# Tiles fetched row by row, from one per round to three per two rounds (layer 1) and four per two rounds (layer 2)

## The chip, the cores and the metric

The kernel runs on one core of a Trainium2 chip. The metric is device time in microseconds (us), the median of several executions; lower is better. A core has a matrix engine (TensorE, PE in the profile), a vector engine (VectorE, DVE), a scalar engine (ScalarE, ACT), GpSimd (POOL) and SyncE (SP). Each runs its own list of instructions in order, and they wait for each other through semaphores. Transfers run on 16 DMA engines; here SP, ACT and POOL issue them. PEq, ACTq, SPq and POOLq are the sequencers that feed the engines, and PEld is the loading of PE's weights.

## The reference

Two layers of a graph network with 12,500 nodes and 200,000 edges, a residual and a layer norm. The edges are sorted by destination.

```python
def _gin_agg(h, src, dst, eps, n_nodes):
    agg = jax.ops.segment_sum(h[src], dst, num_segments=n_nodes)
    return (1.0 + eps) * h + agg

h = _gin_agg(x, src, dst, eps1, n)            # 256 features
h = jax.nn.relu(h @ W1a + b1a)                # 256 -> 512
h = jax.nn.relu(h @ W1b + b1b)                # 512 -> 512
h = _gin_agg(h, src, dst, eps2, n)            # 512 features
h = jax.nn.relu(h @ W2a + b2a)                # 512 -> 512
out = h @ W2b + b2b                           # 512 -> 256
return _layernorm(x + out, axis=-1)
```

`h[src]` reads 200,000 rows from memory, of 1 KB in layer 1 (`x`) and of 2 KB in layer 2 (`hidden`).

## The kernel before

**Tiling.** The sorted edges are cut into 112 windows of 14 tiles of 128 edges (`TILES`, `N_WIN`). Four windows (`WINS`) are a round, 28 rounds (`ROUNDS`) a layer, two windows a half round. A window's edges end in at most 128 neighbouring nodes, from a base node (`base_i`).

**A tile's way.** POOL gathers the 128 source rows of a tile into `rows` with one indirect DMA (`gather_window`, L506), by the indices in `src_idx`. `rows` is a ring of four windows in layer 1 and of two in layer 2; before POOL writes into a group of tiles again it waits until PE has summed it (`groups_summed`, L504). DVE makes a 128 x 128 matrix of ones and zeros from the destinations (`onehot`, L906). PE multiplies the two and sums the window in `sum_ps` (`sum_part`, L618). Two tiles of a window go through a high and a low part instead, made by ACT (`split_high`, L753, L756) and DVE (L995, from ACT's copy), and are multiplied in L631 and, for the tile that the next window shares, L604. DVE adds the window's own rows (`own`) and gives `z` (L954).

**A half round's way.** PE transposes `z` (L648), ACT copies (`zT` in layer 1, `hT` with its relu in layer 2, L767), PE makes the products (L659, L684). In layer 1 ACT copies the result to `staged`, and SP stores it to `hidden`. In layer 2 DVE adds the residual `x` (`resid`, L968), ACT and DVE normalise (`std` L786, `staged` L790), and SP stores to `out`. PE and ACT run the half round of the round before between the sums of the present windows. Layer 2 begins when all of `hidden` is stored.

**The fetched tile.** In the 26 steady rounds of a layer (all but the first and the last, `STEADY`) tile 11 of window 3 (`FETCH_T`, `FETCH_J`) is not gathered by POOL. SP loads its 128 source numbers (`fetch_idx`, L404), DVE multiplies them by the length of a row (`fetch_at`), and SP and ACT fetch the rows one by one into `fetched`: a load of up to 20 addresses into registers (TENSOR_LOAD, L321), then a DMA of one row for each (L331). SP fetches 80 rows in four bursts of 20 (`SP_CHUNKS`), ACT 48 in bursts of 8, 16, 8 and 16 (`ACT_CHUNKS`). PE's matmul for that tile waits for the rows in `sum_part` (`fetch_landed`).

**Order on the queues.** SP's round (`round_steps`): indices of windows 2 and 3, burst 0, wait for `z` of the round before (`z_done`), own rows, store of window 0, residual rows, burst 1, store 1, list of the next tile, indices of windows 0 and 1 of the next round, burst 2, store 2, burst 3, store 3. The indices of a window (`src_idx`, `dst_idx`, L341, L345) are loaded window by window; each waits until the window of the round before is summed (L380). Node numbers are loaded into registers before each use (`node_regs`). ACT's half round (`half_steps`) in layer 2: copies of the transposes, `split_high`, burst, normalise, `split_high`, burst.

Of the kernel before, what the change touches and what calls it, by code (L numbers as in the profile page):

```python
# [39 lines left out]
P = 128  # L40
# [28 lines left out]
SP_ROWS = sum(SP_CHUNKS)  # L69
EARLY = 4  # L70
# [19 lines left out]
def build(nc, x, src, dst, src_tiles, dst_tiles, w1a, b1a, w1b, b1b, w2a, b2a, w2b, b2b, eps1, eps2, out):  # L90
    ctx = ExitStack()
    with ctx:
# [17 lines left out]
        fetched = sb("fetched", [P, F_HID])  # L110
        fetch_idx = sb("fetch_idx", [1, P], I32)
        fetch_at = sb("fetch_at", [1, P], I32)
        high = sb("high", [P, 2, SPLIT_T * F_HID], F32R)
        low = sb("low", [P, 2, SPLIT_T * F_HID], F32R)
        src_idx = sb("src_idx", [P, WINS, TILES], I32)
        dst_idx = sb("dst_idx", [P, WINS, 1 + TILES], I32)
# [76 lines left out]
        src_loaded = [sem(f"src_loaded{j}") for j in range(WINS)]  # L193
        dst_loaded = [sem(f"dst_loaded{j}") for j in range(WINS)]
# [3 lines left out]
        fetch_idx_in = sem("fetch_idx_in")  # L198
        fetch_at_ready = sem("fetch_at_ready")
        fetch_landed = [sem(f"fetch_landed{k}") for k in range(P // ROWS_SEM)]  # L200
# [90 lines left out]
        FIRST, STEADY, LAST = range(3)  # L291

        def gathered(kind, j, t):

            if kind == LAST and j == WINS - 1:
                return t < LAST_TILES
            return not (kind == STEADY and j == FETCH_J and t == FETCH_T)

        def gathers_in(layer, kind, slot, to=WINS):
            return sum(slot_of(layer, j, t) == slot and gathered(kind, j, t) for j in range(to) for t in range(TILES))  # L300

        def gathers_to(layer, r, kind, j, t):

            slot, r0 = slot_of(layer, j, t), layer * ROUNDS
            count = layer * (gathers_in(0, FIRST, slot) + (ROUNDS - 2) * gathers_in(0, STEADY, slot)
                             + gathers_in(0, LAST, slot)) + gathers_in(layer, kind, slot, j + 1)
            if kind != FIRST:
                count += gathers_in(layer, FIRST, slot) + (r - r0 - 1) * gathers_in(layer, STEADY, slot)
            return 16 * count

        def fetches_to(r, layer):
            return r - 2 * layer
# [11 lines left out]
        def fetch_rows(eng, kind, p0, n, layer):  # L324

            row = F_TAB[layer] * 4
            flat = table[layer].bitcast(U8).rearrange("n f -> (n f)")
            starts = load_regs(kind, fetch_at[0:1, p0:p0 + n], (N_NODES - 1) * row,
                               "each row's DMA checks its own address in the table")
            for p, at in enumerate(starts, start=p0):  # L330
                eng.dma_start(fetched[p:p + 1, 0:F_TAB[layer]].bitcast(U8),  # L331
                              flat[bass.ds(at, row)].rearrange("(o b) -> o b", o=1)
                              ).then_inc(fetch_landed[p // ROWS_SEM], 16)

# [3 lines left out]
        def _(sp):  # L338
            def load_src(w, j):

                sp.dma_start(src_idx[:, j, :], src_tiles[:, bass.ds(w * TILES, TILES)]).then_inc(src_loaded[j], 16)  # L341

            def load_dst(w, j):

                sp.dma_start(dst_idx[:, j, :], dst_tiles[:, bass.ds(w * TILES, 1 + TILES)]).then_inc(dst_loaded[j], 16)  # L345
# [3 lines left out]
            for j in range(EARLY):  # L349
                load_src(j, j)  # L350
# [4 lines left out]
            with nc.allow_non_contiguous_dma(reason="one node of each window"):  # L355
# [4 lines left out]
                         .rearrange("(w s) -> w s", s=SPACING)[:, 0:P]).then_inc(cuts_in, 16)  # L360
            general = load_flag(sp)
# [5 lines left out]
            def load_nodes(tile, F, tab, v, windows, layer, loaded):  # L367

                for j, node in zip(windows, node_regs(v + windows[0] - layer * N_WIN, len(windows))):
# [5 lines left out]
            def round_loads(r, layer, first_round, windows=range(WINS)):  # L375
                for j in windows:
                    if not (layer == 0 and first_round):

                        sp.wait_ge(groups_summed, groups_after((r - 1) * WINS + j))
                        sp.nop(nofuse=True)  # L380
                    if not (layer == 0 and first_round and j < EARLY):
                        load_src(r * WINS + j - layer * N_WIN, j)
                    load_dst(r * WINS + j - layer * N_WIN, j)

            def own_load(r, layer):
                with sp.If(general):
                    load_nodes(own, F_TAB[layer], base_table[layer], r * WINS, range(WINS), layer, own_loaded)
                with sp.Else():
                    load_nodes(own, F_TAB[layer], table[layer], r * WINS, range(WINS), layer, own_loaded)

            def store_windows(q, windows, layer):

                done, to = (b_read, hidden) if layer == 0 else (staged_done, out)
                for j, node in zip(windows, node_regs(q * WINS + windows[0] - layer * N_WIN, len(windows))):
# [6 lines left out]
            def load_fetch_idx(r, layer):  # L401

                at = ((r * WINS + FETCH_J - layer * N_WIN) * TILES + FETCH_T) * P
                sp.dma_start(fetch_idx[:, :], src[bass.ds(at, P)].rearrange("(a b) -> a b", a=1)).then_inc(fetch_idx_in, 16)  # L404

            for layer in range(2):
                F = F_TAB[layer]
                r0 = layer * ROUNDS
                round_loads(r0, layer, True)
                if layer:  # L410
                    store_windows(ROUNDS - 1, range(WINS), 0)
# [29 lines left out]
                own_load(r0, layer)  # L441
                if layer:
                    load_nodes(resid, F_OUT, x, r0 * WINS, (0, 1), layer, resid_loaded)

                load_fetch_idx(r0 + 1, layer)
                round_loads(r0 + 1, layer, False, (0, 1))

                def fetch_chunk(n):
                    fetch_rows(sp, mybir.EngineType.SP, sum(SP_CHUNKS[:n]), SP_CHUNKS[n], layer)

                def round_steps(r, next_fetch=False, last=False):
                    round_loads(r, layer, False, (2, 3))
                    if not last:
                        sp.wait_ge(fetch_at_ready, fetches_to(r, layer))
                        sp.nop(nofuse=True)
                        fetch_chunk(0)
# [6 lines left out]
                    if not last:  # L463
                        fetch_chunk(1)
                    store_windows(r - 1, (1,), layer)
                    if next_fetch:
                        load_fetch_idx(r + 1, layer)
                    if not last:
                        round_loads(r + 1, layer, False, (0, 1))
                        fetch_chunk(2)  # L470
# [592 lines left out]
```

## Time and profile before

| | |
|---|---|
| median of 3 executions | 3927.16 us (3924.67 to 3933.33) |
| profiled execution | 3924.95 us |
| its span, first to last instruction | 3923.2 us, granted TensorE clock 0.986 |
| PE busy | 3539.7 us (90%) |
| POOL busy | 2930.8 us (75%), 3074 gathers (1537 a layer) |
| DVE, ACT busy | 1253.8 us (32%), 825.9 us (21%) |
| moved by DMA | 726.19 MB, mean 185 GB/s |

Busy time of POOL is that of its gather instructions; the pauses between them, in which its sequencer prepares the next, are not counted. Row DMAs that SP and ACT issue are not counted as busy time of an engine either, and SP has no busy time at all. The gathers of layer 1 lie between 4 and 1939 us of the span, those of layer 2 between 1971 and 3903.

### The profile page before, as it was taken

To read this page: it belongs to the slowest core of one execution; us is meant where nothing else is said; L and a number is where in the kernel's file an instruction comes from. 1 tells how busy PE (TensorE), PEld (TensorE's weight loads), DVE (VectorE), ACT (ScalarE), POOL (GpSimd) and SP (SyncE) were. 2 spreads that over 40 slices of the span, in tenths; PEclk is the share of its full clock that TensorE was granted. 3 is DMA by queue.
4 is the path that set the end of the run, shared out by engine and by line. 5 is a ranking of instruction groups with operands and counts; after the bars stand their busy time and mean duration, and the time that the engine had idled before them with its cause. 6 is when DMAs were issued, how large, how long until landed. Compare 5 with 4: busy or idle time off the path is not lost.

```text
span 3923.2 us, 60407 instructions
## 1 busy us (share of the span) xinstructions
PE 3539.7 (90%) x12080; PEld 2133.7 (54%) x12080; DVE 1253.8 (32%) x4742; ACT 825.9 (21%) x1676; POOL 2930.8 (75%) x3083
## 2 busy tenths in 40 slices
PE   5998999899999988999889999999999999999998
PEld 4776667666666666766634444444444444444444
DVE  3222222222222222222223334343333434334343
ACT  1221222222222221222212122122121212122121
POOL 7777777777777777777567777777777777777776
PEclk9999999999999999999999999999999999999999
DMA  5444444444444444444368787787878778787886
GB/s 154 135 129 133 129 131 128 128 132 128 134 128 131 128 126 134 128 134 127 106 206 253 237 254 238 242 248 236 253 238 252 237 239 250 237 253 238 247 242 203
DMA packets 359815, 726.19 MB, mean 185 GB/s; under 512 B 131686, under 2 KB 178698, under 8 KB 359780
## 3 DMA queue, kind: packets, MB, share of 16 engines
q0 software_dynamic: 196736, 604.57, 52.0%
q1 hardware_dynamic: 154322, 114.25, 9.5%
q10 hardware_dynamic: 8722, 7.00, 0.6%
q14 instruction: 25, 0.20, 0.0%
q8 instruction: 10, 0.16, 0.0%
HBM read 681.49 MB, written 44.04 MB: 185 GB/s over the span
## 4 chain that ended last, share of the span: by engine, by line
POOL 65%; issue 21%; PE 9%; DMA 2%; POOLq 1%; ACTq 1%; DVE 0%; ACT 0%; SPq 0%; DVEq 0%
POOL rows L506 65%; PE a_ps L659 3%; PE sum_ps L618 3%; PE b_ps L684 2%; DMA rows<-hidden,src_idx 1%; DMA rows<-in_x,src_idx 1%; POOLq L503 1%; DMA before_cut<-in_dst 0%; PE sum_ps L631 0%; POOLq L504 0%; PE t_ps L648 0%; ACTq L331 0%; ACT zT L764 0%; ACTq L733 0%; POOLq L553 0%
## 5 line engine op out<-in xcount | busy, mean ns | idle before, releaser
L618 PE MATMUL sum_ps<-rows,onehot 128*128 128x256 f32 (+1 forms) x5260 | 1910.2, 500 | 192.8 <-DMA rows<-hidden,src_idx 95.1
L506 POOL DMA_INDIRECT rows<-hidden,src_idx x1537 | 1463.7, 952 | 500.9 <-issue 497.6
L506 POOL DMA_INDIRECT rows<-in_x,src_idx x1537 | 1465.7, 954 | 470.5 <-issue 463.0
L618 PEld LDWEIGHTS sum_ps<-rows,onehot 128*128 128x128 f32 x5260 | 940.5, 190 | 1043.4 <-DMA rows<-hidden,src_idx 520.2
L906 DVE TENSOR_SCALAR onehot<-iota,dst_rel 128x128 fp32r<-128x128 f32 x3375 | 697.2, 299 | 8.0
L954 DVE SCALAR_TENSOR_TENSOR z<-own,own_scale,sum_ps 128x256 f32<-128x256 f32 (+1 forms) x224 | 137.5, 614 | 1506.6 <-PE sum_ps L631 1493.0
L659 PE MATMUL a_ps<-aT,w1b_s 128*128 128x256 f32 x1792 | 396.0, 379 | 0.6 <-ACT aT L773 0.6
L684 PE MATMUL b_ps<-w2a_s,hT 128*128 128x512 f32 x896 | 393.8, 592 | 0.6 <-ACT hT L773 0.6
L659 PEld LDWEIGHTS a_ps<-aT,w1b_s 128*128 128x128 f32 x1792 | 340.4, 190 | 47.2 <-ACT aT L773 1.0
L684 PEld LDWEIGHTS b_ps<-w2a_s,hT 128*128 128x128 f32 x896 | 170.2, 190 | 191.3 <-issue 187.5
L659 PE MATMUL a_ps<-zT,w1a_s 128*128 128x256 f32 x896 | 228.8, 413 | 38.5 <-ACT zT L764 38.5
L995 DVE TENSOR_TENSOR low<-rows,a_ps 128x512 fp32r<-128x512 f32 x222 | 149.9, 686 | 272.8 <-ACT a_ps L756 272.8
L767 ACT ACTIVATE hT<-t_ps,b2a_s 128x256 f32<-128x256 f32 x224 | 94.2, 471 | 666.4 <-PE t_ps L648 666.4
L753 ACT ACTIVATE high<-rows 128x512 fp32r<-128x512 f32 x333 | 206.5, 620 | 80.2 <-DMA rows<-hidden,src_idx 80.2
L684 PE MATMUL b_ps<-w2b_s,hT 128*128 128x256 f32 x896 | 223.3, 392 | 0.0
L659 PEld LDWEIGHTS a_ps<-zT,w1a_s 128*128 128x128 f32 x896 | 175.3, 206 | 84.1 <-ACT zT L764 53.1
L631 PE MATMUL sum_ps<-high,onehot 128*128 128x256 f32 (+1 forms) x444 | 215.8, 496 | 0.0
L648 PE MATMUL t_ps<-ident,z 128*128 128x128 f32 x672 | 122.2, 298 | 100.3 <-DVE z L954 80.9
L995 DVE TENSOR_TENSOR low<-rows,t_ps 128x512 fp32r<-128x512 f32 x111 | 75.9, 684 | 391.6 <-ACT t_ps L756 391.5
L684 PEld LDWEIGHTS b_ps<-w2b_s,hT 128*128 128x128 f32 x896 | 161.0, 189 | 54.5 <-issue 37.2
L968 DVE TENSOR_TENSOR staged<-b_ps,resid 128x256 f32<-128x256 f32 x112 | 47.5, 424 | 419.7 <-DMA resid<-in_x 366.0
L773 ACT ACTIVATE hT<-a_ps,b1b_s 128x256 f32<-128x256 f32 x224 | 106.3, 474 | 333.8 <-PE a_ps L659 333.8
(72 smaller groups left out, 1477.3 us busy)
## 6 DMA issues: line engine op xcount, KB each, us to landing
fetched<-in_x SPq DMA_DIRECT2D x2080, 1.0 KB
fetched<-hidden SPq DMA_DIRECT2D x2080, 2.0 KB
hidden<-staged SPq DMA_DIRECT2D x112, 256.0 KB, 2.3
own<-hidden SPq DMA_DIRECT2D x112, 256.0 KB
rows<-in_x,src_idx POOLq DMA_INDIRECT x1537, 2.8
rows<-hidden,src_idx POOLq DMA_INDIRECT x1537, 4.0
fetched<-in_x ACTq DMA_DIRECT2D x1248, 1.0 KB
fetched<-hidden ACTq DMA_DIRECT2D x1248, 2.0 KB
```

Source lines behind the costliest of these rows:

```text
L506: pool.indirect_dma_start(out=rows_at(layer, j, t, t + 1), out_offset=None, in_=table[layer][0:N_NODES, :], in_offset=bass.IndirectOffsetO ...
L618: mm = nc.tensor.matmul(into, onehot[:, j % 2, 1 + t, :].bitcast(F32), tile, start=(t == 0 and not shared), stop=(cut_short and t == LAST_ ...
L631: mm = nc.tensor.matmul(into, onehot[:, j % 2, 1 + t, :], part(tile, layer, j, t, t + 1), start=False, stop=last)
L648: mm = nc.tensor.transpose(into[:, j * P:(j + 1) * P], z[:, j0 + j, k * P:(k + 1) * P], ident[:, :])
L659: mm = nc.tensor.matmul(a_ps[:, m % 2, 0:NODES_H], w[:, k, m * P:(m + 1) * P], inT[:, k, :], start=(k == 0), stop=(k == blocks - 1))
L684: mm = nc.tensor.matmul(into, hT[:, k, j * P:(j + 1) * P], w_last[layer][:, k, :], start=(k == 0 and layer == 0), stop=(k == MB - 1))
L753: nc.scalar.activation(part(high, layer, j, t0, t1).rearrange(form, t=t1 - t0), here, ACT.Copy).then_inc(high_done, 1)
L767: nc.scalar.activation(hT[:, k, :], t_ps[:, k % 2, 0:NODES_H], ACT.Relu, bias=b2a_s[:, k:k + 1]).then_inc(t_read, 1)
L773: nc.scalar.activation(to[:, m, :], a_ps[:, m % 2, 0:NODES_H], ACT.Relu, bias=bias[:, m:m + 1]).then_inc(a_read, 1)
L906: nc.vector.tensor_scalar(onehot[:, slot, t, :], iota[:, :], dst_rel[:, slot, t:t + 1], None, ALU.is_equal).then_inc(onehot_built, 1)
L954: nc.vector.scalar_tensor_tensor(out=z[:, j, 0:F], in0=own[:, j, 0:F], scalar=own_scale[:, layer:layer + 1], in1=sum_ps[:, j % 2, 0:F], op ...
L995: nc.vector.tensor_tensor(part(low, layer, j, t0, t1).rearrange(form, t=t1 - t0), rows_at(layer, j, t0, t1).rearrange(form, t=t1 - t0), hi ...
```

## The change

The loops of all engines go over 13 pairs of rounds (`PAIRS`), an odd and an even one, instead of over 26 rounds. Fetched row by row is tile 11 of these windows: in layer 1 window 2 of the odd and windows 1 and 3 of the even round, in layer 2 windows 1 and 3 of both (`FETCHED`). Each has a buffer of its own, with its list, addresses and semaphores (`BUFFERS` = 4). Of a tile's 128 rows SP fetches 76 in layer 1 and 68 in layer 2, ACT the other 52 and 60. SP's work of a pair is cut into eight steps at multiples of four rows (`SP_STEPS`, `QUAD`), ACT's is given per half round (`ACT_QUADS`); a register load takes at most 20 addresses (`MOST_REGS`) of one tile. `STREAM` lists the order: the tiles 1, 2 (and 3) of this pair, then tile 0 of the next (`later`). The first tile 0 of a layer is fetched by SP alone (`fetch_first`).

Besides, the source and destination indices of all four windows of a round are loaded together, one round ahead, into one of two buffers; POOL waits for them once a round. SP loads the nodes of two rounds once a round (8 registers), and its step of rows stands ahead of the wait for `z`, the own rows' load right behind that wait.

```diff
-FETCH_J, FETCH_T = WINS - 1, TILES - 3
+PAIRS = (ROUNDS - 2) // 2
+FETCHED = (((ODD, 2), (EVEN, 1), (EVEN, 3)), ((ODD, 1), (ODD, 3), (EVEN, 1), (EVEN, 3)))
+FETCH_T = TILES - 3
+STREAM = (((1, 0), (2, 0), (0, 1)), ((1, 0), (2, 0), (3, 0), (0, 1)))
-ROWS_SEM = 16
-SP_CHUNKS = (20, 20, 20, 20)
-ACT_CHUNKS = (8, 16, 8, 16)
+ROWS_SEM = 32
+SP_ROWS = (76, 68)
+SP_STEPS = 8
+QUAD = 4
+ACT_QUADS = (((1, 2, 7), (1, 2, 7), (1, 2, 7), (1, 2, 6)), ((0, 5, 10),) * 4)
+MOST_REGS = 20
...
-            return not (kind == STEADY and j == FETCH_J and t == FETCH_T)
+            return not (t == FETCH_T and (kind, j) in FETCHED[layer])
...
+        def shares(layer, p0, n, lo, hi):
+            of = [(b, later, p) for b, later in STREAM[layer] for p in range(p0, p0 + n)][lo * QUAD:hi * QUAD]
...
+                sp.dma_start(src_idx[:, k, :], src_tiles[:, bass.ds(n * WINS * TILES, WINS * TILES)]
+                             ).then_inc(src_loaded[k], 16)
...
+                def round_steps(rd, ends=False):
+                    nodes = node_regs((r - 1 - r0) * WINS, 2 * WINS)
+                    if steady:
+                        fetch_step(k, rd.pair, ends)
                     sp.wait_ge(z_done, r * WINS)
                     sp.nop(nofuse=True)
-                    own_load(r, layer)
-                    store_windows(r - 1, (0,), layer)
+                    own_load(nodes[WINS:], layer)
+                    if rd.kind != LAST:
+                        load_src(r + 1 - r0, 1 - PARITY[rd.kind])
+                        load_dst(r + 1 - r0, 1 - PARITY[rd.kind])
...
+                    store_windows(r - 1, (0,), nodes[0:], layer)
                     if layer:
-                        load_nodes(resid, F_OUT, x, (r - 1) * WINS, range(2, 2 + WINS), layer, resid_loaded)
...
+                        load_nodes(resid, F_OUT, x, range(HALF, HALF + WINS), nodes[HALF:], resid_loaded)
+                    if steady:
+                        fetch_step(k + 1, rd.pair, ends)
+                    store_windows(r - 1, (1,), nodes[1:], layer)
+                    if steady:
+                        fetch_step(k + 2, rd.pair, ends)
...
+                fetch_first()
+                with sp.Fori(0, PAIRS - 1) as i:
+                    for rd in pair_rounds(layer, i):
+                        round_steps(rd)
```

POOL, layer 2, the last window of a round in the loop over rounds: first as it stood. L501 is the wait ahead of a window's first group, L503 that of the other groups, L553 the loop's end.

```order
L501 ISA
L506 DMA rows<-hidden,src_idx 128x512 x2
L503 ISA
L506 DMA rows<-hidden,src_idx 128x512 x4
L503 REGISTER_ALU
L506 DMA rows<-hidden,src_idx 128x512 x4
L503 REGISTER_ALU
L506 DMA rows<-hidden,src_idx 128x512 x3
L553 REGISTER_ALU
L553 COMPARE_AND_BRANCH
```

And in the changed kernel, window 3 of the odd round and the start of the even one:

```order
L562 ISA
L567 DMA rows<-hidden,src_idx 128x512 x2
L564 ISA
L567 DMA rows<-hidden,src_idx 128x512 x4
L564 REGISTER_ALU
L567 DMA rows<-hidden,src_idx 128x512 x4
L564 REGISTER_ALU
L567 DMA rows<-hidden,src_idx 128x512 x3
L555 ISA
L562 ISA
```

Before, only window 3 has a group of three; now windows 1 and 3 of each round have one, and L555, the wait for the source indices, stands once a round.

SP, layer 2, from the indices of window 3 to the own rows (L386 chooses between two tables for them, L454 is the wait for the addresses), as it stood:

```order
L379 ISA
L341 ISA
L341 DMA src_idx<-in_src_tiles 128x14
L345 DMA dst_idx<-in_dst_tiles 128x15
L454 REGISTER_ALU
L321 TENSOR_LOAD fetch_at
L331 DMA fetched<-hidden 1x2048 x20
L386 COMPARE_AND_BRANCH
L321 ISA
L321 TENSOR_LOAD base_i
L370 ISA
```

And in the changed kernel, from the start of the loop over pairs to the same place (L511 is the wait for `z`, L495 that for the addresses):

```order
L534 ISA
L357 TENSOR_LOAD base_i
L495 ISA
L435 ISA x2
L435 DMA fetch_idx<-in_src 1x128
L435 ISA
L435 DMA fetch_idx<-in_src 1x128
L357 TENSOR_LOAD fetch_at
L367 DMA fetched<-hidden 1x2048 x20
L357 TENSOR_LOAD fetch_at
L367 DMA fetched<-hidden 1x2048 x12
L511 ISA
```

The burst of 20 that stood there has become a step of 32 rows in two bursts, the indices are gone from ahead of it, and two lists of row numbers stand there.

ACT, layer 2, the end of a half round: behind the second `split_high` and ahead of the copies of the next transposes (L762), as it stood:

```order
L753 ACTIVATE high<-rows 128x512
L755 REGISTER_ALU
L756 ACTIVATE a_ps<-rows 128x512
L321 TENSOR_LOAD fetch_at
L331 DMA fetched<-hidden 1x2048 x16
L762 ISA
L767 ACTIVATE hT<-t_ps,b2a_s 128x256
```

And in the changed kernel (L826 for L762):

```order
L817 ACTIVATE high<-rows 128x512
L819 REGISTER_ALU
L820 ACTIVATE a_ps<-rows 128x512
L357 TENSOR_LOAD fetch_at
L367 DMA fetched<-hidden 1x2048 x20
L357 TENSOR_LOAD fetch_at
L367 DMA fetched<-hidden 1x2048 x20
L826 ISA
L831 ACTIVATE hT<-t_ps,b2a_s 128x256
```

Where one burst of 16 rows stood, there are two of 20.

## Rows read from the trace of the kernel before

**Rows 1.** The page, part 4: the chain, share of the span by engine.
```profile
POOL 65%; issue 21%; PE 9%; DMA 2%; POOLq 1%; ACTq 1%; DVE 0%; ACT 0%; SPq 0%; DVEq 0%
```

**Rows 2.** Groups by line: busy us, mean ns, then idle us before, releasers.
```profile
L506 POOL DMA_INDIRECT rows<-in_x,src_idx x1537 | 1465.7, 954 | 470.5 <-issue 463.0 <-PE sum_ps L618 4.9 <-DMA src_idx<-in_src_tiles 2.4
L506 POOL DMA_INDIRECT rows<-hidden,src_idx x1537 | 1463.7, 952 | 500.9 <-issue 497.6 <-PE sum_ps L631 3.1 <-PE sum_ps L618 0.3
```

**Rows 3.** Timeline of POOL, each layer's ends: start, length (us), [idle before].
```profile
4.48 1.16 POOL L506 DMA_INDIRECT rows<-in_x,src_idx  x1 [2.37 <-DMA src_idx<-in_src_tiles]
...
1937.44 0.95 POOL L506 DMA_INDIRECT rows<-in_x,src_idx  x1 [0.30 <-issue]
1970.99 0.94 POOL L506 DMA_INDIRECT rows<-hidden,src_idx  x1 [32.60 <-issue]
...
3902.03 0.95 POOL L506 DMA_INDIRECT rows<-hidden,src_idx  x1 [0.30 <-issue]
```

**Rows 4.** Windows, busy us: PE, PEld, DVE, ACT, POOL; clock, DMA share, GB/s.
```profile
2475.00:2544.00 69.00, 63.48 (x178) 29.67 (x177) 26.53 (x95) 14.34 (x30) 52.22 (x56) 1.00 0.80 241
```

**Rows 5.** The chain in order of time, start and length (us), layer 1.
```profile
62.25 3.72 PE a_ps L659 x16
...
93.44 3.72 PE a_ps L659 x16
```

**Rows 6.** Timeline of PE in a half round of layer 2.
```profile
2496.77 0.65 PE L648 MATMUL t_ps<-ident,z 128*128 128x128 f32 x4 [0.84 <-DVE z L954]
...
2507.42 7.03 PE L618 MATMUL sum_ps<-rows,onehot 128*128 128x512 f32 x16
...
2515.68 3.20 PE L618 MATMUL sum_ps<-rows,onehot 128*128 128x512 f32 x6
...
2528.83 0.80 PE L631 MATMUL sum_ps<-high,onehot 128*128 128x512 f32 x1
...
2531.16 0.66 PE L648 MATMUL t_ps<-ident,z 128*128 128x128 f32 x4 [0.84 <-DVE z L954]
```

**Rows 7.** Waits of SP's queue, ten rounds of layer 2: us, times, longest.
```profile
SPq L380 <- PE sum_ps L631: 199.7, 21, 13.5
```

**Rows 8.** Timeline of SP's queue in a round of layer 2.
```profile
2479.36 6.42 SPq L331 DMA_DIRECT2D fetched<-hidden  x20
...
2488.02 0.36 SPq L341 DMA_DIRECT2D src_idx<-in_src_tiles  x1
2488.47 0.38 SPq L345 DMA_DIRECT2D dst_idx<-in_dst_tiles  x1
```

**Rows 9.** Register loads in those ten rounds: ns min/median/max.
```profile
L321 SPq TENSOR_LOAD <-base_i x60: 283/466/1332, 2474.6 to 3164.8; - x60
...
L321 SPq TENSOR_LOAD <-fetch_at x40: 1197/1270/1716, 2478.1 to 3154.0; - x40
```

**Rows 10.** Timeline of ACT and its queue in a half round of layer 2.
```profile
2509.06 0.20 ACT L786 ACTIVATE std<-var_eps 128x2 f32<-128x2 f32 x1 [7.93 <-DVE var_eps L977]
...
2515.69 5.37 ACTq L331 DMA_DIRECT2D fetched<-hidden  x16
2531.64 0.84 ACT L767 ACTIVATE hT<-t_ps,b2a_s 128x256 f32<-128x256 f32 x2 [16.21 <-PE t_ps L648]
```

**Rows 11.** DMA, same rounds: packets, MB, share of engines; us to landing.
```profile
q0 software_dynamic: 43939, 144.01, 69.2%
q1 hardware_dynamic: 30307, 23.01, 10.7%
q10 hardware_dynamic: 960, 0.98, 0.5%
...
rows<-hidden,src_idx POOLq DMA_INDIRECT x550, 4.0
...
resid<-in_x SPq DMA_DIRECT2D x40, 128.0 KB, 5.5
```

**Rows 12.** Groups by line, as rows 2: matmuls on the fetched tiles.
```profile
L618 PE MATMUL sum_ps<-fetched,onehot 128*128 128x256 f32 (+1 forms) x104 | 46.2, 529 | 9.6 <-DMA fetched<-in_x 9.6
```

More of the change, by code:

```diff
@@ L440, in _ @@
                     sp.nop()
-                own_load(r0, layer)
+                nodes = node_regs(0, WINS)
+                own_load(nodes, layer)
+                for b in range(len(FETCHED[layer])):
+                    load_fetch_idx(b, 0, layer)
                 if layer:
[L443 to L456, printed above, removed]
+                    load_nodes(resid, F_OUT, x, (0, 1), nodes[:HALF], resid_loaded)
+                    load_src(1, 1)
+                    load_dst(1, 1)
+                def fetch_first():
+                    sp.wait_ge(fetch_at_ready, starts_to(layer, 0, 0))
+                    sp.nop(nofuse=True)
+                    for p0 in range(0, P, MOST_REGS):
+                        fetch_rows(sp, mybir.EngineType.SP, 0, p0, min(MOST_REGS, P - p0), layer)
@@ L823, in _, with round_halves @@
+                    if steady:
+                        fetch_chunk(2, q, rd.pair, ends)
+                def round_halves(rd, ends=False):
+                    half_steps(2 * rd.r - 1, 2, rd, rd.r - 1, ends)
+                    half_steps(2 * rd.r, 0, rd, rd.r, ends)
+                first, last = first_round(layer), last_round(layer)
                 for j in range(HALF):
-                    split_high(j, first, FIRST)
+                    split_high(j, first)
                 if layer == 0:
@@ L834, in _ @@
+                with act.Fori(0, PAIRS - 1) as i:
+                    for rd in pair_rounds(layer, i):
+                        round_halves(rd)
+                for rd in pair_rounds(layer, PAIRS - 1):
+                    round_halves(rd, ends=True)
+                round_halves(last)
+                h = 2 * last.r + 1
                 copy_transposes(h)
@@ new lines, in round_sums @@
+                def round_sums(rd, ends=True):
+                    r = rd.r
+                    for j in range(WINS):
+                        result = None
+                        if j == 0:
+                            result = (2 * r - 1, 2, r - 1, resid_batches(r))
+                        elif j == HALF:
+                            result = (2 * r, 0, r, resid_batches(r))
+                        sums(rd, j, result=result)
+                        if (rd.kind, j) in FETCHED[layer] and not ends:
+                            fetch_start(FETCHED[layer].index((rd.kind, j)), rd.pair + 1)
@@ new lines, in _ @@
+                first, last = first_round(layer), last_round(layer)
+                for b in range(len(FETCHED[layer])):
+                    fetch_start(b, 0)
+                for j in range(WINS):
+                    sums(first, j, reused=(layer == 1),
+                         result=(2 * first.r, 0, first.r, resid_batches(first.r)) if j == HALF else None)
+                with dve.Fori(0, PAIRS - 1) as i:
+                    for rd in pair_rounds(layer, i):
+                        round_sums(rd, ends=False)
```

363 lines of the change are left out of this document (198 added, 165 removed).

## The prediction

> **What bounds the kernel now.** First the page's chain of the work that ended last: 65% of the span lie on POOL and 21% are "issue", time in which an engine waits for nothing that the profile shows [rows 1]. Next the groups of instructions by line: a gather is 0.95 us and has 0.30 us of pause ahead of it, whether it brings rows of 1 KB (layer 1) or 2 KB (layer 2); that pause is the "issue" of the chain; PE ended 4.9 us of them in layer 1 and 3.4 us in layer 2 [rows 2]. So POOL gathers at an even pace and is almost never held up. The pace, from the first and the last start of each layer in POOL's timeline [rows 3]: (1937.44 - 4.48) / 1536 = 1.2584 us in layer 1, (3902.03 - 1970.99) / 1536 = 1.2572 us in layer 2. A steady round has 55 gathers, 69.2 us. In layer 2 PE is busy for 63.5 us of a stretch of 69 us, at a granted clock of 1.00 (the 2.4 GHz level), so PE is the fuller engine and yet not the bound; DMA is at 0.80 there [rows 4].
>
> How much nearer could POOL come to PE? In layer 1 before round 4 the chain runs over PE: the same step comes at 62.25 and at 93.44 us, 31.19 us a half round, 62.4 a round [rows 5]. In layer 2 a half takes 34.39 us, 2496.77 to 2531.16; without its waits for rows it would be 18.91 (2496.77 to 2515.68), 12 tiles of two matmuls at 7.03 / 16 (10.55) and the 2.33 from the last split parts to the next transposes: 31.8, 63.6 a round [rows 6].
>
> **What the change removes.** In the 26 steady rounds of a layer 13 x 3 tiles instead of 26 are fetched row by row in layer 1, and 13 x 4 in layer 2: 13 and 26 gathers fewer. A mean round of layer 1 becomes 54.5 x 1.2584 = 68.6 us, one of layer 2 54 x 1.2572 = 67.9; PE's 62.4 and 63.6 leave 6.2 and 4.3, so all of it should be had. 13 x 1.2584 + 26 x 1.2572 = 16.4 + 32.7 = **49.0 us**. PE and DVE do the same products and sums as before.
>
> **What it adds, engine by engine (layer 2, the tighter one).** None of this is on the chain now; each has to fit into 67.9 us.
>
> SP: in ten rounds (690 us) it waits 199.7 us, so it is occupied 49.0 us a round [rows 7]. A burst of 20 rows takes 6.42 us, 0.326 a row [rows 8]. Layer 2 goes from 80 rows a round to 4 x 68 / 2 = 136: + 18.3. Register loads of addresses go from 4 to 8, median 1.27 us [rows 9], some now for 12 or 16 registers: + 4.5 to + 5.1. Node loads go from 6 to 1, median 0.47, with pauses around them: - 2.3 to - 3.0. Three of the four pairs of index loads go, 0.83 us a pair from 2488.02 to the end of the second, and their waits: - 2.5 to - 3.4. A second list of row numbers per round is one more small load, + 0.4 to + 0.6 [rows 8]. Sum 49.0 + 18.3 + 4.5 - 3.0 - 3.4 + 0.6 = 66.0, at worst 68.2; the low end is nearer, since most of SP's pauses of about 1 us are such loads and waits. That is 1.9 us under 67.9. In layer 1 (114 rows a round) 34 more rows instead of 56 leave it further from its 68.6.
>
> ACT: a half round of layer 2 gets 60 rows where 24 stood. Ahead of the normalisation stand 20 instead of 8: 12 x 0.336 (a burst of 16 takes 5.37) = + 4.0, into 7.93 us of waiting [rows 10]. Behind it stand 40 instead of 16, with one more load: 8.1 + 1.3 = 9.4 us, between the end of the burst now, 2515.69 + 5.37 = 2521.06, and the copy of the transposes at 2531.64: 10.6 us free, 10.1 in the shorter half. That is 0.7 us to spare; if it is overrun PE's transposes wait, and PE's spare 33.95 - 31.8 = 2.1 us a half covers it. In the half in which the normalisation now waits longest, it waits for the residual by way of DVE, which comes earlier (next paragraph). So I put ACT at nothing, but it is the second engine that is nearly full.
>
> Moves on SP: the row bursts now stand ahead of the wait for the sums and of the own rows' load, and POOL waits for nothing that is queued right behind them: its only load from SP, the source indices of a round, comes one round ahead, right behind the own rows. The residual loads, which now stand behind a burst of 6.42 us, come ahead of it in the new order; a wait of DVE gets shorter, worth nothing at the end. The rows come into three or four buffers and are asked for up to a round ahead of their use, so landing has time. The 128 rows that SP issues alone at each layer's start, 7 x 1.27 + 128 x 0.326 = 50.6 us, have a round to hide in (POOL's gathers of the first round need 56 x 1.257 = 70.4): nothing, up to + 5 if they do not.
>
> POOL waits for indices once a round instead of four times. From no change to at most 69.15 - 55 x (0.95 + 0.30) = 0.4 us a round, 20 us in all, could hang on that; I take nothing, since the waits that rows 2 name are not those for indices: that line has 2.4 us, at the very start.
>
> **The sum.** 3924.95 (the profiled execution) - 49.0 = 3875.9. The median of the runs is 2.2 above the profiled one: **3878 us**.
>
> **Rivals.** *A row-issuing engine becomes the bound in layer 2.* For it: SP at 66.0 to 68.2 of 67.9, ACT with 0.7 us to spare, and SP's bodies of code twice as long. If going back to the loop's start cost a round trip to memory once per pair of rounds, like the residual's 5.5 us from issue to landing [rows 11], SP would need 66.0 + 2.7 = 68.7, and layer 2 would gain 26 x (69.15 - 68.7) = 11.7 instead of 32.7: 3924.95 - 16.4 - 11.7 + 2.2 = 3899. At the 68.2 + 2.7 = 70.9 it would lose 45. Against it: POOL's own loop goes back once a round and the gathers keep their 1.25 us. (The Trainium skill, "Runtime: NRT & Kernel Launch", section "Instruction fetch mechanics", has most engines hold 512 instructions and fetch on a branch whose target lies outside; SP's pair of rounds in layer 2 has 272 row DMAs, each with the instruction that forms its address, and would not fit, where a round before would. No row here shows such a fetch on SP; the rule would make this rival out of the forecast.)
>
> *One DMA engine becomes full in layer 2: slower.* ACT's queue took 0.5% of 16 engines over 690 us for 480 rows, 55 us or 0.115 a row, with 2 packets each [rows 11]. If a row, which cannot be split over partitions, always goes to the same engine, that one has had 69.2% of 69 us for its part of the gathers (47.7), about 6.8 for the other loads and 128 x 0.115 = 14.7 for rows: 69.2 of 69.1. With 256 rows it would need 46.9 + 6.5 + 29.4 = 82.8 of 67.9. Against it: by that count it would be full now, yet PE's matmuls on fetched rows have waited only 9.6 us, all of them in layer 1 [rows 12]; so busy shares hold waiting, and the true need is less. It decides from the point where that need passes 67.9. At the middle, 75.3 a round: + 26 x 6.2 = 161 in layer 2, 3924.95 - 16.4 + 161 + 2.2 = 4072. (The Trainium skill, "DMA: Bandwidth & Descriptors", section "Why a DMA increments its semaphore by 16 and not by 1", says that a DMA which cannot be split uses one engine, the lowest-numbered. Two packets a row agree with one engine for a row; that it is always the same one no row of mine shows. By the rule this rival's premise holds, and only the true need is open.)
>
> *The gain does not arrive:* the first rows of each layer come late, or POOL's pace gives way as transfers crowd (0.80 of DMA time becomes 0.82), by as much as was saved: 3927.
>
> **Chances.** Forecast 0.57; issue-bound 0.23 (3899); one full engine 0.13 (4072); gain lost 0.07. The forecast and the second case are faster than before by over 0.2%, about what a measurement of this kernel can tell from no change: faster 0.80, same 0.07, slower 0.13. For the range: downward half of the 20 us of POOL's waits, 3868; upward over the issue-bound case to the lost gain, 3932, which leaves out the full engine and little else.
>
> **What would show it.** Starts of gathers still 1.25 us apart, POOL rows still in the chain with two thirds, 1524 and 1511 gathers, layer 2 of about 1511 x 1.257 = 1899 us; SP waiting under 3 us a round and ACT's idle time ahead of the normalisation nearly gone. The issue-bound case would show POOL waiting for PE, and PE for fetched rows or own rows, with SP without any wait. The full engine would show rows landing later than 4.0 us [rows 11] and PE waiting for fetched rows in layer 2. I am wrong if POOL's pace itself differs, or if SP's 66 us leave out a cost that only long bodies of code have.

## The result and the profile after

The changed kernel takes 4050.34 us (median of 4, 4045.09 to 4061.64) against 3929.65 of the kernel before on the same chips: a ratio of 1.0312, 95% interval 1.0286 to 1.0337. It is slower by 3.1%, where 1.3% faster was forecast. The profiled execution has a span of 4043.3 us, 120.1 more than before.

POOL's timeline gives the place (start us, length, instruction, idle before); it answers to [rows 3].

```profile
5.55 1.16 POOL L567 DMA_INDIRECT rows<-in_x,src_idx  x1 [3.44 <-DMA src_idx<-in_src_tiles]
...
2006.88 0.94 POOL L567 DMA_INDIRECT rows<-in_x,src_idx  x1 [0.30 <-issue]
2078.87 0.94 POOL L567 DMA_INDIRECT rows<-hidden,src_idx  x1 [71.05 <-issue]
...
4008.61 0.95 POOL L567 DMA_INDIRECT rows<-hidden,src_idx  x1 [0.31 <-issue]
```

From these, layer by layer: "pace" is the time from first to last start over the number of gathers less one, "gap" lies between the layers, "tail" from the last gather's start to the end of the span.

| us | gathers, pace in layer 1 | gap | gathers, pace in layer 2 | tail |
|---|---|---|---|---|
| before | 1537, 1.2584 | 33.6 | 1537, 1.2572 | 21.2 |
| after | 1524, 1.3141 | 72.0 | 1511, 1.2780 | 34.7 |
| difference in time | + 68.4 | + 38.4 | - 1.3 | + 13.5 |

With 1.1 us at the start that is the 120.1. The gathers are fewer, as forecast, but in layer 1 they come at a slower pace, and the gap grows since POOL's ring of four windows lets it end layer 1 ahead of a PE that has fallen behind. In layer 2 the 26 saved gathers, 32.7 us, are given back by the pace.

The page's chain, which was POOL's for two thirds [rows 1], now is:

```profile
PE 43%; SPq 22%; ACTq 15%; issue 11%; DMA 3%; ACT 2%; POOL 2%; DVE 1%; POOLq 0%; DVEq 0%
```

and the waits (who waited for whom: us in total, times, longest) name ACT: PE waits for zT in layer 1 and for hT in layer 2, and POOL waits for PE, 165 us where it was 8 [rows 2].

```profile
PE a_ps L722 <- ACT zT L828: 209.1, 56, 6.5
...
PE t_ps L711 <- ACT hT L831: 139.1, 56, 6.0
...
POOL rows L567 <- PE sum_ps L694: 103.9, 78, 3.9
...
POOL rows L567 <- PE sum_ps L681: 60.7, 110, 3.8
```

**Layer 1, ACT.** Two timelines of ACT: first the kernel before (this stretch was not read ahead of the prediction), from the burst of rows to the copy zT of the next half round, then the changed kernel.

```profile
450.38 5.29 ACTq L331 DMA_DIRECT2D fetched<-in_x  x16
461.04 0.60 ACT L764 ACTIVATE zT<-t_ps 128x512 f32<-128x512 f32 x1 [11.01 <-PE t_ps L648]
```

```profile
423.18 0.60 ACT L828 ACTIVATE zT<-t_ps 128x512 f32<-128x512 f32 x1 [10.65 <-issue]
...
449.52 10.28 ACTq L367 DMA_DIRECT2D fetched<-in_x  x28
459.91 0.60 ACT L828 ACTIVATE zT<-t_ps 128x512 f32<-128x512 f32 x1 [10.78 <-issue]
```

Before, the burst ended at 455.67 and 5.4 us were free until PE had the transposes. Now 28 rows stand there instead of 16, the copy follows at once, and what ended ACT's idle time is its own issue and no longer PE: the copy is late. From zT to zT it takes 36.7 us, where POOL's pace, at 54.5 gathers a round, asks for 34.3. (The engine's idle time, 11.01, holds the burst, which its queue issues: half of what looks free was taken.)

**And PE's clock.** PE's timeline at that place, after and before:

```profile
419.55 0.66 PE L711 MATMUL t_ps<-ident,z 128*128 128x128 f32 x4 [0.57 <-DVE z L1032]
423.83 6.20 PE L722 MATMUL a_ps<-zT,w1a_s 128*128 128x256 f32 x16 [3.62 <-ACT zT L828]
```

```profile
420.94 0.70 PE L618 MATMUL sum_ps<-rows,onehot 128*128 128x256 f32 x2 [0.62 <-DMA rows<-in_x,src_idx]
...
425.86 0.66 PE L648 MATMUL t_ps<-ident,z 128*128 128x128 f32 x4 [0.58 <-DVE z L954]
427.20 3.72 PE L659 MATMUL a_ps<-zT,w1a_s 128*128 128x256 f32 x16 [0.69 <-ACT zT L764]
```

The same 16 matmuls take 6.20 instead of 3.72 us. The windows over the two (columns as in [rows 4]) show a granted clock of 0.50, the 1.2 GHz level, behind the wait of 3.62 us, and 1.00 before:

```profile
423.00:428.00 5.00, 4.17 (x10) 3.36 (x11) 0.00 (x0) 1.42 (x3) 3.77 (x5) 0.50 0.52 160
```

```profile
426.50:431.00 4.50, 3.81 (x20) 3.29 (x20) 0.00 (x0) 2.06 (x5) 3.27 (x5) 1.00 0.40 105
```

The loss begins in the opening rounds, ahead of the first jump back (at 236 us). There PE and not POOL sets the pace, at 31.2 us a half before the change [rows 5]. In the changed kernel, PE's first product in the half ahead of the first burst of 28 and in the one behind it:

```profile
94.36 3.72 PE L722 MATMUL a_ps<-zT,w1a_s 128*128 128x256 f32 x16 [0.69 <-ACT zT L828]
...
128.69 5.30 PE L722 MATMUL a_ps<-zT,w1a_s 128*128 128x256 f32 x16 [3.82 <-ACT zT L828]
```

The granted clock is 1.00 up to and through that wait of 3.82 us and 0.50 from 128.5 to 131. From then on the slower product makes the next copy late again: from zT to zT it is 36.8 us on average from 267 to 957.

**The jump back.** ACT's loop ends in a branch. The first and last starts (us) of the branch and of the instruction after it in ten rounds of layer 1 (267 to 957 us), before and after:

```profile
L828 ACTq COMPARE_BRANCH  x10: 45/45/45, 283.9 to 905.1; - x10
L828 ACTq FUSED_REGOPS  x10: 41/41/41, 284.1 to 905.3; - x10
```

```profile
L905 ACTq COMPARE_BRANCH  x4: 50/50/50, 384.2 to 826.9; - x4
L905 ACTq FUSED_REGOPS  x4: 59/59/59, 387.4 to 829.9; - x4
```

It was 0.2 us once a round and is 3.0 to 3.2 once a pair at these two passes; the median of the trace is 3.3. On SP it went from 0.25 to 3.3 as well. The page's table of DMA queues has one of kind "instruction" (packets, MB, share), before and after:

```profile
q14 instruction: 25, 0.20, 0.0%
```

```profile
q14 instruction: 342, 2.80, 0.2%
```

In the ten rounds of layer 2 that [rows 7] show it moved nothing before and 70 packets now: code is loaded all along, where before it was not.

**Layer 2.** SP's waits in the ten rounds that answer to [rows 7]; of 199.7 us it has 1.2 left:

```profile
SPq L512 <- DVE z L1032: 1.2, 2, 0.7
```

The rows of the DMA view and the matmuls on fetched tiles, for the rival of one full engine:

```profile
rows<-hidden,src_idx POOLq DMA_INDIRECT x544, 4.8
```

```profile
L681 PE MATMUL sum_ps<-fetched,onehot 128*128 128x512 f32 (+1 forms) x182 | 76.3, 501 | 0.0
```

Gathers land 0.8 us later than in [rows 11], but PE waits for no fetched row at all.

### The profile page after: what moved, and what is told of

The parts are those of the page before. It is cut to its first block, busy times and chain, and to the rows that moved or that the text cites. A ratio compares the mean times of both kernels' runs of the same rounds, so it can differ in the third digit from the quotient of the medians.

```text
span 4043.3 us, 68881 instructions
## 1 busy us (share of the span) xinstructions
PE 3543.4 (88%) x12080; PEld 2281.6 (56%) x12080; DVE 1258.5 (31%) x4765; ACT 823.7 (20%) x1676; POOL 2897.2 (72%) x3044
## 4 chain that ended last, share of the span: by engine, by line
PE 43%; SPq 22%; ACTq 15%; issue 11%; DMA 3%; ACT 2%; POOL 2%; DVE 1%; POOLq 0%; DVEq 0%
PE a_ps L722 17%; SPq L367 13%; PE sum_ps L681 12%; ACTq L367 12%; PE b_ps L747 11%; SPq L357 4%; ACTq L357 3%; SPq L410 2%; DMA resid<-in_x 2%; POOL rows L567 2%; ACT zT L828 1%; SPq L429 1%; PE sum_ps L666 1%; PE sum_ps L694 1%; ACT t_ps L820 1%
## 5 line engine op out<-in xcount | busy, mean ns | idle before, releaser
L567 POOL DMA_INDIRECT rows<-hidden,src_idx x1511 | 1440.8, 954 | 560.9 <-issue 489.4
L681 PE MATMUL sum_ps<-rows,onehot 128*128 128x256 f32 (+1 forms) x5182 | 1791.5, 497 | 26.6 <-DMA rows<-hidden,src_idx 21.1
L681 PEld LDWEIGHTS sum_ps<-rows,onehot 128*128 128x128 f32 x5182 | 998.4, 195 | 707.5 <-issue 580.5
L722 PE MATMUL a_ps<-zT,w1a_s 128*128 128x256 f32 x896 | 316.5, 529 | 209.1 <-ACT zT L828 209.1
L722 PEld LDWEIGHTS a_ps<-zT,w1a_s 128*128 128x128 f32 x896 | 240.9, 278 | 275.5 <-ACT zT L828 222.4
L711 PEld LDWEIGHTS t_ps<-ident,z 128*128 128x128 f32 x672 | 76.4, 152 | 274.6 <-ACT hT L831 157.0
```

What stands on the lines that cost most here:

```text
L567: pool.indirect_dma_start(out=rows_at(layer, j, t, t + 1), out_offset=None, in_=table[layer][0:N_NODES, :], in_offset=bass.IndirectOffsetO ...
L681: mm = nc.tensor.matmul(into, onehot[:, j % 2, 1 + t, :].bitcast(F32), tile, start=(t == 0 and not shared), stop=(cut_short and t == LAST_ ...
L711: mm = nc.tensor.transpose(into[:, j * P:(j + 1) * P], z[:, j0 + j, k * P:(k + 1) * P], ident[:, :])
L722: mm = nc.tensor.matmul(a_ps[:, m % 2, 0:NODES_H], w[:, k, m * P:(m + 1) * P], inT[:, k, :], start=(k == 0), stop=(k == blocks - 1))
```

## The experiments

The theory after this: in layer 1 ACT's burst right ahead of zT makes PE wait, and the low clock and the jump add to it; in layer 2 SP's turn is longer than POOL's. The rivals: the new loops and loads cost by themselves; the amount of issuing costs, wherever it stands; the row DMAs fill a DMA engine.

### Everything but the additional tiles

```diff
-FETCHED = (((ODD, 2), (EVEN, 1), (EVEN, 3)), ((ODD, 1), (ODD, 3), (EVEN, 1), (EVEN, 3)))
+FETCHED = (((ODD, 3), (EVEN, 3)), ((ODD, 3), (EVEN, 3)))
-SP_ROWS = (76, 68)
+SP_ROWS = (80, 80)
-STREAM = (((1, 0), (2, 0), (0, 1)), ((1, 0), (2, 0), (3, 0), (0, 1)))
+STREAM = (((1, 0), (0, 1)), ((1, 0), (0, 1)))
-ACT_QUADS = (((1, 2, 7), (1, 2, 7), (1, 2, 7), (1, 2, 6)), ((0, 5, 10),) * 4)
+ACT_QUADS = (((0, 2, 4),) * 4, ((0, 2, 4),) * 4)
```

> The new loops over pairs, the merged index loads, the new order on SP and the early first tile, but with one tile per round fetched row by row in both layers (window 3, 80 rows by SP, 48 by ACT, bursts of 8 and 16 per half round on ACT), as before the change. Theory (the extra rows on ACT and SP are what costs): as many gathers as before at POOL's pace of 1.257 to 1.258 us, 3915 to 3935 us. Rival (the new loops, loads or order cost by themselves): over 3950. Rival (one DMA engine full by rows): as many rows as before, so 3915 to 3935 too.

Measured: 3927.91 us, ratio 0.9997 (0.9987 to 1.0006). Loops over pairs, merged index loads, the new order on SP and the early first tile neither cost nor give anything that can be measured here, where SP still waits 234 us in ten rounds of layer 2 and has time for its jumps. So POOL's fewer waits for indices are worth nothing, as I had taken them, and what costs is the additional rows.

### Layer 1: the same rows on ACT, in another place

```diff
-ACT_QUADS = (((1, 2, 7), (1, 2, 7), (1, 2, 7), (1, 2, 6)), ((0, 5, 10),) * 4)
+ACT_QUADS = (((1, 4, 5), (1, 4, 5), (1, 4, 5), (1, 4, 4)), ((0, 5, 10),) * 4)
```

> The changed kernel, but of ACT's rows in layer 1 eight per half round stand ahead of the copies of the product (16 instead of 8 there) and are taken from the burst ahead of the copy of the transposes zT (20 instead of 28); the number of rows on ACT, SP and the DMA engines is the same. Theory (the burst right ahead of zT is what makes PE wait, a matter of place): 2.6 us less ahead of zT a half, layer 1 falls from 36.7 us a half back toward POOL's 34.3, 3930 to 3975 us. Rival (ACT has too much to issue in all, wherever it stands): within 10 us of 4050. Rival (row DMAs fill one DMA engine): within 10 us of 4050.

Measured: 3921.31 us, ratio 0.9975 (0.9966 to 0.9985), 129 us less than the changed kernel and 9 below the lower end expected. Not one row less is issued, so neither the amount on ACT nor the DMA engines was it. PE's wait for zT in ten rounds, 267 to 957 (77.4 us with the bursts of 28):

```profile
PE a_ps L722 <- ACT zT L828: 13.7, 20, 0.7
```

Layer 1 is back at 1.2575 us a gather and the gap at 29.7 us: the 106.8 us that layer 1 and the gap had lost are back, and layer 2 begins 20.6 us sooner than before the change, 16.4 of it for the 13 gathers. In the opening rounds zT stays 31.2 us apart (94.69, 125.88, 157.07).

### Layer 1: work for PE in the wait

```diff
+                        for n in range(12):
+                            nc.tensor.matmul(a_ps[:, n % 2, 0:NODES_H], w1a_s[:, 0, 0:P], w1b_s[:, 0, 0:NODES_H],
+                                             start=True, stop=True)
                         first_product(h)
```

> The changed kernel with 12 matmuls on constants more in each half round of layer 1, between PE's transposes and the first product, where PE waits 3.6 us for zT; they write banks that the product overwrites, and the output stays the same. Theory (PE's granted clock falls in that wait to the 1.2 GHz level, and the first product at 6.2 instead of 3.7 us lengthens ACT's and PE's chain by 2.4 us): the clock stays up, a half falls from 36.7 toward 34.5 us, 3940 to 4000 us although PE has 155 us more work. Rival (the clock is only a symptom, the chain over ACT's burst has 36.7 us anyway): 4045 or more.

Measured: 4006.50 us, ratio 1.0193 (1.0176 to 1.0210), just above what was expected: 44 us less than the changed kernel with more work. PE's timeline shows the filler (twelve matmuls, 24 in the trace) and the product behind it:

```profile
419.75 5.34 PE L757 MATMUL a_ps<-w1b_s,w1a_s 128*128 128x256 f32 x24
424.93 3.62 PE L722 MATMUL a_ps<-zT,w1a_s 128*128 128x256 f32 x16
```

The product has its 3.62 us again, and the mean clock of ten rounds is 1.00 instead of 0.92. From zT to zT it is 35.4 us (422.95 to 458.39); the filler ends some 1.4 us behind zT's copy, so that the clock alone would take a half from 36.7 to about 34.0, an estimate from these two rows. The low clock is a cause and not only a sign: by that estimate the bursts of 28 would have fitted POOL's 34.3 barely without it.

### Layer 1: ACT's loop written out

```diff
-                with act.Fori(0, PAIRS - 1) as i:
-                    for rd in pair_rounds(layer, i):
-                        round_halves(rd)
+                if layer == 0:
+                    for i in range(PAIRS - 1):
+                        for rd in pair_rounds(layer, i):
+                            round_halves(rd)
+                else:
...
```

> The changed kernel, but ACT's loop over pairs of layer 1 is written out, so that nothing jumps back; bursts of 28 rows ahead of zT as in the changed kernel. In its trace ACT loses 3.2 us at each jump, once in four half rounds. Theory A (without the jump the 28 rows just fit, by the 5.5 us that the trace of before has free between the burst of 16 and zT; the jump tips it, and the low clock keeps it there): layer 1 back near POOL's pace, 3920 to 3960 us. Theory B (28 rows alone overrun the half, the jump only adds to it): 12 jumps of 3.2 us, 38 us less: 4005 to 4020. Rival (the jump costs nothing): 4045 or more.

Measured: 4014.68 us, ratio 1.0211 (1.0194 to 1.0228): theory B. The jumps cost about what they last: the twelfth branch leaves the loop, and the eleven jumps back are 37.6 us in the trace of the changed kernel, of which 35.7 were had. PE still waits 64.6 us for zT in ten rounds (77.4 with the loop), at a granted clock of 0.93. As in the changed kernel, PE waits 3.9 us behind the first burst of 28. Bursts of 28 at the low clock overrun the half without any jump.

### Layer 2: three tiles instead of four

```diff
-FETCHED = (((ODD, 2), (EVEN, 1), (EVEN, 3)), ((ODD, 1), (ODD, 3), (EVEN, 1), (EVEN, 3)))
+FETCHED = (((ODD, 2), (EVEN, 1), (EVEN, 3)), ((ODD, 2), (EVEN, 1), (EVEN, 3)))
-SP_ROWS = (76, 68)
+SP_ROWS = (76, 76)
-STREAM = (((1, 0), (2, 0), (0, 1)), ((1, 0), (2, 0), (3, 0), (0, 1)))
+STREAM = (((1, 0), (2, 0), (0, 1)), ((1, 0), (2, 0), (0, 1)))
-ACT_QUADS = (((1, 2, 7), (1, 2, 7), (1, 2, 7), (1, 2, 6)), ((0, 5, 10),) * 4)
+ACT_QUADS = (((1, 2, 7), (1, 2, 7), (1, 2, 7), (1, 2, 6)), ((0, 3, 7), (0, 3, 7), (0, 3, 7), (0, 3, 6)))
```

> The changed kernel, but layer 2 with three tiles per two rounds as layer 1 has (76 rows by SP, 52 by ACT, bursts of 12 and 28 per half round on ACT). Theory (SP has no wait left in layer 2, its round takes 69 to 71 us): SP has waits again, POOL's pace is 1.257 us over 1524 gathers of layer 2, 1915 us instead of 1930, and the end comes sooner by some 13 us: 4015 to 4035 us with layer 1 as it is. Rival (one DMA engine full by rows): 25% fewer rows, layer 2 faster by over 30 us. Rival (neither SP nor rows matter in layer 2): 13 more gathers, slower by 16 us, about 4066.

Measured: 4017.51 us, ratio 1.0226 (1.0209 to 1.0243), as the theory had it. SP waits 74.5 us in ten rounds, the pace of layer 2 is 1.2591, the tail 20.4 us. 13 gathers more, and yet 33 us less.

### Both

The two edits together.

> The two mends together: eight of ACT's rows per half round of layer 1 stand ahead of the product's copies instead of ahead of zT, and layer 2 has three fetched tiles per two rounds (76 rows SP, 52 ACT). Theory (the two losses are apart, ACT's place in layer 1 and SP's full queue in layer 2): layer 1 as in that run (1.2575 us a gather), layer 2 as in the other (1.259 us over 1524 gathers, 20 us after the last gather), 3912.8 - 1962.5 + 1938 = 3888, so 3880 to 3900 us, faster than before by 1%. Rival (they share a cause, so that the second mend adds nothing): 3915 to 3925.

Measured: 3896.07 us, ratio 0.9915 (0.9898 to 0.9931). The losses of the layers are apart and nearly add up: 154 us less than the changed kernel, where the two edits alone had 129 and 33. This version is 0.85% faster than the kernel before.

### Layer 2: rows from SP to ACT, and back

Four tiles again, with layer 1 mended; SP 60 rows of each tile, and in another kernel 76.

```diff
-SP_ROWS = (76, 68)
+SP_ROWS = (76, 60)
-ACT_QUADS = (((1, 2, 7), (1, 2, 7), (1, 2, 7), (1, 2, 6)), ((0, 5, 10),) * 4)
+ACT_QUADS = (((1, 4, 5), (1, 4, 5), (1, 4, 5), (1, 4, 4)), ((0, 6, 11),) * 4)
```

```diff
-SP_ROWS = (76, 68)
+SP_ROWS = (76, 76)
-ACT_QUADS = (((1, 2, 7), (1, 2, 7), (1, 2, 7), (1, 2, 6)), ((0, 5, 10),) * 4)
+ACT_QUADS = (((1, 4, 5), (1, 4, 5), (1, 4, 5), (1, 4, 4)), ((0, 4, 9),) * 4)
```

> With the mend in layer 1; in layer 2 the four tiles per two rounds stay, but SP fetches 60 rows of each and ACT 68 (24 ahead of the normalisation, 44 ahead of the copies hT). SP has 16 rows a round less, 5.2 us; ACT 8 a half round more, 2.6 us. Theory (SP's full queue sets layer 2, ACT's late hT follows from it by way of the residual): layer 2 back to about 67.9 us a round, 3885 to 3905. Rival (ACT's burst ahead of hT sets it): a half up to 2.6 us longer, 3980 to 4060.

> With the mend in layer 1; in layer 2 four tiles per two rounds, SP 76 rows of each, ACT 52 (16 and 36 a half). SP has 16 rows a round more, 5.2 us; ACT 8 a half less. Theory (SP's full queue sets layer 2): 26 x 5.2 us more, 4030 to 4060. Rival (ACT's burst ahead of hT sets it): 3885 to 3905.

Measured: 3927.58 us, ratio 0.9994 (0.9978 to 1.0011) with 60 rows, 4062.37, ratio 1.0339 (1.0322 to 1.0356) with 76. The second is the theory's: pace 1.3716, a round of 54 x 1.3716 = 74.1 us against 68.8 with 68 rows, and 5.3 us for 16 rows are SP's 0.33 a row. The first is neither's. With 60 rows SP has waits again, but PE waits for hT nearly as long as with 68 rows and layer 1 mended (53.8):

```profile
PE t_ps L711 <- ACT hT L831: 48.9, 20, 6.0
```

```profile
SPq L512 <- DVE z L1032: 59.7, 10, 8.1
```

The pace is 1.2787, and the chain in these ten rounds goes over ACT's rows and loads of addresses with 28% (22.9 and 5.4), where SP's have 67% (50.6 and 16.8, from 2100 to 3000 us) in the run with 68 rows on SP and ACT's early burst below. So ACT, with 68 rows a half, stands in the chain in SP's place. Relieving SP at ACT's cost moves the wait from one queue to the other. That it is the 44 rows ahead of hT and not the 68 in all is only argued from PE's wait.

### Layer 2: rows on ACT ahead of the normalisation

There ACT waits for DVE and the residual in any case. First with 68 rows a tile on SP, then with 64, both with layer 1 mended.

```diff
-ACT_QUADS = (((1, 2, 7), (1, 2, 7), (1, 2, 7), (1, 2, 6)), ((0, 5, 10),) * 4)
+ACT_QUADS = (((1, 4, 5), (1, 4, 5), (1, 4, 5), (1, 4, 4)), ((0, 8, 7),) * 4)
```

```diff
-SP_ROWS = (76, 68)
+SP_ROWS = (76, 64)
-ACT_QUADS = (((1, 2, 7), (1, 2, 7), (1, 2, 7), (1, 2, 6)), ((0, 5, 10),) * 4)
+ACT_QUADS = (((1, 4, 5), (1, 4, 5), (1, 4, 5), (1, 4, 4)), ((0, 8, 8),) * 4)
```

> With the mend in layer 1; in layer 2 four tiles per two rounds and 68 rows of each by SP, 60 by ACT as in the changed kernel, but of ACT's 60 rows a half 32 stand ahead of the normalisation, where ACT waits for DVE, and 28 ahead of the copies hT (20 and 40 in the changed kernel). Theory A (ACT's burst ahead of hT makes PE wait in layer 2, SP's full queue alone costs little): PE's wait for hT, 54 us in ten rounds, goes to 7, layer 2 near POOL's pace, 3880 to 3900 us. Theory B (SP's turn of 69 to 71 us sets layer 2 whatever ACT does): 3910 to 3930.

> The same with 64 rows of each tile by SP and 64 by ACT, 32 ahead of the normalisation and 32 ahead of hT: SP has 8 rows a round less, 2.6 us, ACT 4 a half more ahead of hT than in the run beside it, 8 fewer than in the changed kernel. Theory (SP and ACT are both full in layer 2 and both have to be relieved): SP has waits again, PE's wait for hT is near 7 us in ten rounds, layer 2 at 1.257 to 1.262 us a gather, 3875 to 3895 us, the fastest of all. Rival (63 to 65 rows on each engine are too many however they stand): 3905 to 3930.

Measured: 3909.14 us, ratio 0.9962 (0.9948 to 0.9976), and 3880.42, ratio 0.9887 (0.9871 to 0.9904). The first is theory B's, just under its lower edge, the second the theory's. With 68 rows SP waits for nothing in ten rounds and the pace is 1.2742: SP's turn is 54 x 1.2742 = 68.8 us. With 64 rows SP waits again,

```profile
SPq L512 <- DVE z L1032: 18.9, 8, 3.9
```

1.9 us a round, and POOL is at its pace of 1.2573 to the last gather. One part of the expectation missed: PE's wait for hT did not go to 7 us but stayed at 45.2 and 43.8. It does not decide here: PE then no longer waits for gathered rows, so the time comes out of what it had to spare. The same holds for PE's clock in layer 2, 0.94 in ten rounds of the changed kernel and 1.00 before: with 64 rows it is 0.95, and POOL keeps its pace.

### Layer 2: SP's loop written out

As the run with 68 rows and ACT's early burst, but SP's loop of layer 2 is unrolled.

```diff
-                with sp.Fori(0, PAIRS - 1) as i:
-                    for rd in pair_rounds(layer, i):
-                        round_steps(rd)
+                if layer == 1:
+                    for i in range(PAIRS - 1):
+                        for rd in pair_rounds(layer, i):
+                            round_steps(rd)
+                else:
...
```

> As the run with 68 rows by SP and 32 of ACT's 60 ahead of the normalisation, but SP's loop over pairs of layer 2 is written out, so that SP jumps back nowhere in it. In that run SP never waits and its turn is 1.2742 x 54 = 68.8 us a round; the jump back takes 3.2 us a pair, 1.6 a round. Theory (the jump is the piece that puts SP's 68 rows over POOL's 67.9): SP's turn is 67.2, SP waits a little, layer 2 at 1.257 to 1.262 us a gather, 3880 to 3895 us. Rival (code that runs straight on has to be brought in at the same price): 3905 to 3915, as with the loop.

Measured: 3877.70 us, ratio 0.9868 (0.9852 to 0.9885), 2 us under the theory's range. It is the lowest of all, though the interval overlaps that of the run with 64 rows. SP waits 13.4 us in ten rounds, the pace is 1.2583, and the chain is POOL's again (page of this kernel):

```profile
POOL 59%; issue 19%; PE 14%; DMA 4%; POOLq 1%; DVE 1%; ACT 0%; ACTq 0%; SPq 0%; DVEq 0%
```

PE's wait for hT is 6.9 us with the same rows on ACT that left 45.2 beside SP's loop: at 68 rows that wait followed from SP's lateness.

SP's turn is now 54 x 1.2583 - 1.3 = 66.6 us, 2.2 less. Eleven jumps of 3.5 us (the median of that layer with the loop), one in two rounds, are 1.7 of it, enough to put 68.8 under POOL's 67.9. The rest fits the address arithmetic that code written out does without: SP's trace has 100 register operations in ten rounds instead of 234. The code is still loaded (63 packets of instructions in these rounds, 70 with the loop), but SP nowhere stops for 3 us to get it.

The Trainium skill, "Runtime: NRT & Kernel Launch", section "Instruction fetch mechanics", says that code is brought in ahead as long as it runs in sequence, and that a taken branch to a place outside what is held waits for it. This run and the same kernel with the loop agree, with no such stop against 3.5 us a jump. The Trainium skill's figure there is 512 instructions held. Here bodies well under that figure paid too: ACT's loop 2.7 to 2.9 us (medians) in the run with one tile a round, where its body has 323 to 346 instructions, while SP's paid 0.25 with 262 in the kernel before.

## Why the prediction was wrong

- **The saving was right.** 13 and 26 gathers fewer at POOL's pace make 49.0 us: where nothing else came into the way the kernel takes 3877.70 us, and 3878 was forecast. That the two agree so closely is chance: in that run the gap between the layers is 4.0 us shorter than before and the tail 3.9 longer. That PE, DVE and the DMA engines have room for that is shown by the same run.
- **Layer 1: the step that failed.** "In layer 1 (114 rows a round) 34 more rows instead of 56 leave it further from its 68.6" is about SP alone, and SP did have room: it waits 142 us in ten rounds of layer 1. ACT in layer 1 was not costed at all, since layer 2 was called the tighter one. In the half shown it had 5.4 us between its burst and zT; 28 rows with a second load of addresses take 10.28 instead of 5.29 us. These 5.0 would just have fitted at POOL's pace; with a jump's share, 3.3 / 4, not. In the opening rounds, where PE set a pace of 31.2, they did not fit at all, and the wait that this made for PE brought the low clock, which added 2.5 us a half for the rest of the layer. This is 106.8 of the 120.1 us, and the run with rows moved took back all of it.
- **Layer 2: mis-sized.** SP's turn was put at 66.0 us, at worst 68.2, against POOL's 67.9. It is 68.8, and 69.0 in the changed kernel itself (54 x 1.2780). The jump (1.6 a round) was left out of the forecast, and the loads of addresses are 8 x 1.32 = 10.6 us a round, against 9.6 to 10.2. Without the jump it is 67.1, in the middle between the two and not near the low end. That rows cost 0.326 us each was right: the run with 76 rows has 0.33.
- **The rival "a row-issuing engine becomes the bound"** had the right mechanism for layer 2, with 68.7 us a round and the jump as a reason; it priced the jump at 5.5 us a pair and it is 3.3, while the loads took part of the rest. It had only the steady rounds: PE ends that far behind POOL that the tail grows by 13.5 us. And it was only set in layer 2.
- **The rival of a full DMA engine** gave 4072, near the result, and was not it. PE never waits for a fetched row, and with 64 rows on SP, and with SP's loop written out, as many rows pass with POOL at full pace; so no DMA engine needs more than the 67.9 us of such a round. Whether all rows go to one engine was not tried.
- **ACT in layer 2.** "0.7 us to spare; ... PE's spare 2.1 us a half covers it" held in part: the wait for hT came, 5.2 us a round, and it cost nothing where SP was relieved (64 rows). With 60 rows on SP and 44 on ACT ahead of hT it stood in the chain.
- **Moves at nothing** (indices, residual, the first tile fetched by SP alone): right, by the run without additional tiles.

## What to carry to other kernels

An engine whose instructions depend on another's in a circle is not judged by its busy sum: look for the stretch between its last instruction of a turn and the first of the next that others wait for, subtract what its queue issues there, and do this in every stage, also in the opening rounds, and not only in the one that looks tighter. Fill waits that exist (ahead of the normalisation, ahead of the product's copies) before those that stand directly ahead of what PE needs. And when two rounds are put into one loop, count what the longer body costs at the jump on each engine that has little to spare.

## What was not expected of the hardware

- **PE's spare time had a price where it stood in one piece.** In the kernel before PE waited for gathered rows too, but in pieces of 0.3 to 0.6 us (the row of 420.94 above is one), at a clock of 0.98 over ten rounds. In the changed kernel it stood 3.62 us ahead of the first product, the clock of the next stretch was 0.50, and the product took 2.5 us longer, by which the next copy was late again. Twelve matmuls that compute nothing of use gave 44 us back. PE was idle for more of the time as well, 88 of 690 us against 60, and no run has the same idle time in small pieces; that the one piece matters is read from where the clock fell.
- **A jump back of 3 us.** The median of a run is 0.2 to 0.25 us for bodies of 162 to 262 instructions on ACT and SP, and 2.7 to 3.4 for bodies of 323 to 763. DVE's loop has 0.27 with bodies of 202 and 309. The instructions are those between two jumps in each trace; what decides between 262 and 323 no run shows.
